# Building an attention mask with 99 indirect stores to device memory in place of one-hot matmuls

## The diff under test

The three PSUM banks, the one-hot tables and their matmuls go. Three tables of 384x384 float32 are laid out in device memory: the first is filled with a large number (on the diagonal -8 times the fourth weight), the others with zeros. VectorE still compares the keys of each chunk, and turns the result into a cell number that is out of bounds for an edge that loses within its chunk. GpSimd then issues 99 indirect stores of 128 elements of four bytes, one for each chunk, in turn into the three tables; a store waits for the store before it into the same table. The host orders the chunks so that a later table wins over an earlier one. GpSimd fetches the three tables, and VectorE merges them with six predicated copies after the first iteration of stage 2. The mask has its sign turned, and the scores subtract it.

```diff
@@ sync
+            sp.wait_ge(first_made, NT + 1)
+            sp.dma_start(tables[0].rearrange("(n p m) o -> p n (m o)", n=NT, p=P), first_table[:]).then_inc(tables_set, 16)
+            for t in range(1, TABLES):
+                sp.dma_start(tables[t].rearrange("(n p m) o -> p n (m o)", n=NT, p=P), zeros[:]).then_inc(tables_set, 16)
...
@@ gpsimd
+            pool.wait_ge(tables_set, 16 * TABLES)
+            pool.wait_ge(values_made, 1)
+            for c in range(CH):
+                t, s = c % TABLES, c // TABLES
+                if c % CPI == 0:
+                    pool.wait_ge(cells_made, c // CPI + 1)
+                if s:
+                    pool.wait_ge(scattered[t], 16 * s)
+                g.indirect_dma_start(out=tables[t], out_offset=bass.IndirectOffsetOnAxis(ap=cell[:, c:c + 1], axis=0),
+                                     in_=value[:, c:c + 1], in_offset=None, bounds_check=N * N - 1,
+                                     oob_is_err=False).then_inc(scattered[t], 16)
+            for t, dest in enumerate((mask_n, *table_sb)):
+                pool.wait_ge(scattered[t], 16 * CPT)
+                g.dma_start(dest[:], tables[t].rearrange("(n p m) o -> p n (m o)", n=NT, p=P)).then_inc(table_in[t], 16)
...
@@ vector
+                    at = bass.ds(block * CPI, n)
+                    v.scalar_tensor_tensor(out=cell[:, at], in0=later_n[:, 0:n], scalar=LOSER, in1=key_col[:, at],
+                                           op0=ALU.mult, op1=ALU.add).then_inc(cells_made, 1)
-
-            def hot(col, c):
-
-                slot = col % 4 if isinstance(col, int) else (CPI0 + c) % 4
-                wait(dve, hot_used, col - 3)
-                v.tensor_scalar(src_hot[:, slot], nodes[:], cols_f[:, 0, bass.ds(col, 1)], None, ALU.is_equal)
-                v.tensor_scalar(dst_hot[:, slot], nodes[:], cols_f[:, 1, bass.ds(col, 1)], value[:, c:c + 1],
-                                ALU.is_equal, ALU.mult).then_inc(hot_made, 1)
...
+            def make_mask(n):
+                for t in range(1, TABLES):
+                    dve.wait_ge(table_in[t - 1], 16)
+                    dve.wait_ge(table_in[t], 16)
+                    ins = v.copy_predicated(mask_n[:, n], table_sb[t - 1][:, n].bitcast(I32), table_sb[t - 1][:, n])
+                    if t < TABLES - 1:
                         step(ins)
                     else:
                         ins.then_inc(mask_made[n], 1)
...
             stage2(0, True, False)
-            make_mask(1, range(2, ETYPES))
+            for n in range(NT):
+                make_mask(n)
             with dve.Fori(1, PAIRS) as i:
                 stage2(i, True, True)
...
@@ tensor
-            def scatter(col, c, first=False):
-
-                slot = col % 4 if isinstance(col, int) else (CPI0 + c) % 4
-                pe.wait_ge(hot_made, col + 1)
-                for n in range(NT):
-                    ins = t_.matmul(bank[BANK_MASK + n][:, 0:N], src_hot[:, slot, n * P:(n + 1) * P],
-                                    dst_hot[:, slot], start=first, stop=False)
-                ins.then_inc(hot_used, 1)
...
+            with pe.Fori(1, KO) as i:
+                for j in range(3):
+                    project1(i, j)
```

More of the change, by code:

```diff
@@ L42 @@
 CPI = 16
-CPI0 = 3
-SPLIT = (range(0, 8), range(8, 12), range(12, 16))
+TABLES = 3
+CPT = CH // TABLES
+LOSER = float(1 << 18)
 COMPARED = (range(0, 5), range(5, 11), range(11, 16))
-GROUP_A = CPI0 + 3 * CPI
 ETYPES = 4
 EPS = 1e-5
-NEG = -3.0e38
-EXP_BASE = 20
+UNSET = 3.0e38
+SIGN = -(1 << 31)
 WO_BY_POOL = (3, 4, 6, 7)
@@ L110, in gnn_ffn_kernel @@
         ew_s = sb("ew_s", [P, 5, ETYPES], F32, early)
-        src_hot = sb("src_hot", [P, 4, N], BF16, edges)
-        dst_hot = sb("dst_hot", [P, 4, N], BF16, edges)
-        nodes = sb("nodes", [P, N], F16, edges)
+        ew_n = sb("ew_n", [P, 3, ETYPES], F32, early)
         later = sb("later", [P, P], F32, edges)
[L116 to L119, removed]
+        off_diag = sb("off_diag", [P, P], F32, edges)
+        on_diag = sb("on_diag", [P, P], F32, edges)
         rows_i = sb("rows_i", [CH, 2, P], I32, edges)
@@ L122, in gnn_ffn_kernel @@
         cols_i = sb("cols_i", [P, 3, CH], I32, edges)
-        cols_f = sb("cols_f", [P, 2, CH], F32, edges)
         key_col = sb("key_col", [P, CH], F32, edges)
-        expo = sb("expo", [P, NT, N], I32, edges)
-        ebase = sb("ebase", [P, CH], I32, edges)
-        etmp = sb("etmp", [P, 2, CH], I32, edges)
+        codes = sb("codes", [P, 2, CH], I32, edges)
+        picked = sb("picked", [P, CH], F32, edges)
         later_n = sb("later_n", [P, CPI], F32, edges)
-        value = sb("value", [P, CPI], F32, edges)
+        first_table = sb("first_table", [P, NT, N], F32, edges)
+        zeros = sb("zeros", [P, NT, N], F32, edges)
+        cell = sb("cell", [P, CH], I32, edges)
+        value = sb("value", [P, CH], F32, edges)
+        table_sb = [sb(f"table_sb{t}", [P, NT, N], F32, edges) for t in range(1, TABLES)]
         edges.close()
@@ L155, in gnn_ffn_kernel @@
         key_dram = nc.dram_tensor("key_scratch", [CH * P], F32, kind="Internal").ap()
[L157 to L160, removed]
+        tables = [nc.dram_tensor(f"mask_table{t}", [N * N, 1], F32, kind="Internal").ap() for t in range(TABLES)]
+        key_bc = probs[:, 0:6, :].rearrange("p a b -> p (a b)")
         x_in = [sem(f"x_in{n}") for n in range(NT)]
@@ L179, in gnn_ffn_kernel @@
         gamma_done = sem("gamma_done")
[L180 to L183, removed]
+        keys_used, cells_made, values_made = sem("keys_used"), sem("cells_made"), sem("values_made")
+        ew_made, first_made = sem("ew_made"), sem("first_made")
+        tables_set = sem("tables_set")
+        scattered = [sem(f"scattered{t}") for t in range(TABLES)]
+        table_in = [sem(f"table_in{t}") for t in range(TABLES)]
         mask_made = [sem(f"mask_made{n}") for n in range(NT)]
@@ L200, in gnn_ffn_kernel @@
         b2_in = sem("b2_in")
-        b2_added, diag_made = sem("b2_added"), sem("diag_made")
+        b2_added = sem("b2_added")
         scores_seen = sem("scores_seen")
-        bits_read, coded = sem("bits_read"), sem("coded")
-        p_pre, expo_read = sem("p_pre"), sem("expo_read")
+        p_pre = sem("p_pre")
         block = ctx.enter_context(nc.Block())
@@ L261, in _ @@
             iteration(0)
-            with sp.Fori(1, KO - 2) as i:
-                fetch_keys(i + 1)
+            with sp.Fori(1, CH // CPI) as i:
+                fetch_keys(i, CPI)
                 iteration(i)
-            with sp.Fori(KO - 2, KO + PAIRS) as i:
+            fetch_keys(CH // CPI, CH % CPI)
+            with sp.Fori(CH // CPI, KO + PAIRS) as i:
                 iteration(i)
@@ L310, in _ @@
                             pattern=[[1, P]], channel_multiplier=-1).then_inc(consts, 1)
[L311 to L328, removed]
             pcount = [0]
@@ L336, in step @@
                 pool.wait_ge(p_pre, pcount[0])
[L338 to L348, removed]
+            g.memset(zeros[:], 0.0).then_inc(first_made, 1)
@@ new lines, in _ @@
+            step(g.memset(first_table[:], UNSET))
+            pool.wait_ge(consts, 3)
+            step(g.tensor_scalar(off_diag[:], ident[:], 0.0, UNSET, ALU.is_equal, ALU.mult))
+            pool.wait_ge(ew_in, 16)
+            pool.wait_ge(a_pre, 3)
+            step(g.tensor_scalar(ew_n[:, 0], ew[:], 0.0, None, ALU.max))
+            step(g.tensor_tensor(ew_n[:, 1], ew_n[:, 0], ew_s[:, 2], ALU.add))
+            g.tensor_scalar(ew_n[:, 2], ew_n[:, 1], -8.0, None, ALU.mult).then_inc(ew_made, 1)
@@ new lines, in _ @@
+            pool.wait_ge(ew_made, 1)
+            step(g.tensor_scalar(on_diag[:], ident[:], ew_n[:, 2, ETYPES - 1:ETYPES], None, ALU.mult))
+            for n in range(NT):
+                g.tensor_tensor(first_table[:, n, n * P:(n + 1) * P], on_diag[:], off_diag[:],
+                                ALU.add).then_inc(first_made, 1)
+            for j in range(3):
+                pool.wait_ge(w_hi_made, j + 1)
+                g.tensor_tensor(w_lo[:, j], raw[:, j], w_hi[:, j].bitcast(F32), ALU.subtract).then_inc(w_lo_made, 1)
@@ L395, in _ @@
             root(0, slice(0, NT))
-            a.activation(ew_s[:, 4], ew_s[:, 0], ACT.Exp, scale=-1.0).then_inc(ew_exp, 1)
+            a.activation(ew_s[:, 3], ew_s[:, 0], ACT.Exp, scale=-1.0)
             def split_at(i, j):
@@ L612, in row_keys, with edge_keys, edge_values @@
                                        op0=ALU.mult, op1=ALU.add).then_inc(key_made, 1)
-            def edge_values():
-                dve.wait_ge(consts, 9)
+            def edge_keys():
                 dve.wait_ge(edges_in, 16)
-                v.tensor_copy(cols_f[:], cols_i[:, 0:2])
                 step(v.scalar_tensor_tensor(out=key_col[:], in0=cols_i[:, 0], scalar=float(N), in1=cols_i[:, 1],
                                             op0=ALU.mult, op1=ALU.add))
[L621 to L624, removed]
+            def edge_values():
```

(153 more changed lines are left out.)

34 lines of the change are left out of this document (12 added, 22 removed).

## The program it belongs to

```python
def _build_mask(edge_index, edge_type, edge_type_weights, dtype):
    src, dst = (edge_index[0], edge_index[1])
    w = jax.nn.softplus(edge_type_weights)
    mask = jnp.full((N, N), -jnp.inf, dtype=dtype)
    mask = mask.at[src, dst].set(w[edge_type - 1])
    diag = jnp.diagonal(mask)
    idx = jnp.arange(N)
    mask = mask.at[idx, idx].set(jnp.where(jnp.isneginf(diag), w[3], diag))
    return mask
q = x @ wq.T + bq
k = x @ wk.T + bk
v = x @ wv.T + bv
q2 = (q @ wiq.T + biq).reshape(N, H, D).transpose(1, 0, 2)
k2 = (k @ wik.T + bik).reshape(N, H, D).transpose(1, 0, 2)
v2 = (v @ wiv.T + biv).reshape(N, H, D).transpose(1, 0, 2)
scores = jnp.einsum('hnd,hmd->hnm', q2, k2) * scale + mask[None]
attn = jax.nn.softmax(scores, axis=-1)
out = jnp.einsum('hnm,hmd->hnd', attn, v2)
out = out.transpose(1, 0, 2).reshape(N, OUT_F)
x = x + (out @ wo.T + bo)
# then x + W2q @ relu(W1q @ layernorm(x) + b1) + b2, W1q and W2q rounded to -1, 0, 1
h = jax.nn.relu(jnp.einsum('bsd,fd->bsf', x, Wq1) + b1)
out = jnp.einsum('bsf,df->bsd', h, Wq2) + b2
```

## Baseline

| | before |
|---|---|
| median of 3 runs | 557.01 us |
| the profiled execution's span | 553.7 us |
| TensorE busy | 528.8 us (96%) |
| VectorE busy | 413.6 us (75%) |
| ScalarE busy | 326.7 us (59%) |
| GpSimd busy | 49.2 us (9%) |
| DMA, mean over the span | 195 GB/s |

### One profiled run, no edit

The page is one execution under the profiler, slowest core; times in us unless marked ns, Lnnn a source line. Parts: engine busy times, 40 slices in busy tenths (PEclk is TensorE's granted clock), DMA queues, the critical chain, the costliest instruction groups (busy, mean ns, idle before and its releaser), DMA issues.

```text
span 553.7 us, 10010 instructions
## 1 busy us (share of the span) xinstructions
PE 528.8 (96%) x3036; PEld 405.1 (73%) x3036; DVE 413.6 (75%) x1028; ACT 326.7 (59%) x493; POOL 49.2 (9%) x38
## 2 busy tenths in 40 slices
PE   1999999999999999999999999997999999999996
PEld 1888888788898899899899897875555555555553
DVE  5999989989879878778678678497656556556553
ACT  5536435237352887887786787513756656656652
POOL 2400000000017000000000003714000000000001
PEclk9999999999999999999999999999999999999999
DMA  5954853847674634624724734630655666665633
GB/s 189 375 197 194 339 218 123 338 172 308 218 254 154 265 113 159 260 93 172 265 80 186 265 95 145 217 115 0 219 197 191 218 194 194 215 198 193 218 123 114
DMA packets 29390, 107.73 MB, mean 195 GB/s; under 512 B 3190, under 2 KB 3644, under 8 KB 28604
## 3 DMA queue, kind: packets, MB, share of 16 engines
q1 hardware_dynamic: 29372, 107.51, 53.9%
HBM read 105.87 MB, written 1.62 MB: 194 GB/s over the span
## 4 chain that ended last, share of the span: by engine, by line
PE 83%; DVE 10%; DMA 2%; issue 2%; ACT 2%; POOL 0%; POOLq 0%; SPq 0%; DVEq 0%; ACTq 0%
PE bank L1256 15%; PE bank L1290 15%; PE bank L1044 14%; PE bank L1046 13%; PE bank L1045 13%; PE bank L1066 8%; PE bank L1166 3%; PE bank L1186 3%; DMA raw<-in_w_slabs 1%; DVE mask L804 1%; DVE probs L802 1%; DMA xs<-in_x 1%; DVE raw L641 1%; DVE w_lo L661 1%; DVE probs L828 1%
## 5 line engine op out<-in xcount | busy, mean ns | idle before, releaser
L956 DVE SCALAR_TENSOR_TENSOR tern<-stream,thr,sgn 128x1024 f16<-128x1024 f32 x64 | 81.5, 1314 | 20.6 <-PE bank L1290 20.4
L417 ACT ACTIVATE stream<-stream 128x2048 f32<-128x2048 f32 x32 | 61.2, 1913 | 54.3 <-DMA stream<-in_ffn_slabs 54.1
L1256 PE MATMUL bank<-h_hi,tern 128*128 128x384 f16 (+2 forms) x272 | 83.6, 317 | 2.6 <-DVE h_lo L976 2.6
L1256 PE MATMUL bank<-h_lo,tern 128*128 128x384 f16 (+2 forms) x272 | 83.6, 317 | 0.0
L1044 PE MATMUL bank<-qkv_hi,w_hi 128*128 128x384 f32 x192 | 68.9, 359 | 1.2 <-DVE qkv_lo L698 0.7
L550 ACT ACTIVATE sgn<-stream,thr 128x1024 f16<-128x1024 f32 x64 | 69.6, 1133 | 0.0
L1044 PE MATMUL bank<-hT_hi,w_hi 128*128 128x384 f32 x192 | 66.8, 348 | 1.2 <-DVE hT_lo L692 1.2
L1046 PE MATMUL bank<-qkv_hi,w_lo 128*128 128x384 f32 x192 | 64.7, 337 | 0.0
L1045 PE MATMUL bank<-qkv_lo,w_hi 128*128 128x384 f32 x192 | 64.6, 337 | 0.0
L1046 PE MATMUL bank<-hT_hi,w_lo 128*128 128x384 f32 x192 | 64.2, 335 | 0.0
L1045 PE MATMUL bank<-hT_lo,w_hi 128*128 128x384 f32 x192 | 64.2, 334 | 0.0
(11 more groups left out here) (159 smaller groups left out, 980.4 us busy)
## 6 DMA issues: line engine op xcount, KB each, us to landing
stream<-in_ffn_slabs SPq DMA_DIRECT2D x32, 1024.0 KB, 6.9
stream<-in_ffn_slabs SPq DMA_DIRECT2D x64, 512.0 KB, 4.1
raw<-in_w_slabs SPq DMA_DIRECT2D x56, 512.0 KB, 5.4
probs<-key_scratch SPq DMA_DIRECT2D x6, 1024.0 KB, 4.7
xs<-in_x SPq DMA_DIRECT2D x3, 512.0 KB, 4.9
out<-xs SPq DMA_DIRECT2D x6, 256.0 KB, 2.2
bor<-in_bo SPq DMA_DIRECT2D x1, 512.0 KB, 4.4
b2r<-in_b SPq DMA_DIRECT2D x1, 512.0 KB, 7.8
```

Source lines behind the costliest of these rows:

```text
L417: a.activation(flat, flat, ACT.Abs, accum_out=gacc[:, bass.ds(g, 1)]).then_inc(gamma_done, 1)
L956: v.scalar_tensor_tensor(out=tern[:, m, u], in0=stream[:, 2 * m + u], scalar=thr[:, m:m + 1], in1=sgn[:, m, u], op0=ALU.is_gt, op1=ALU.min ...
L1256: ins = t_.matmul(bank[BANK_HID + u][:, at], tern[:, 0, u, ko * P:(ko + 1) * P], h[:, ko, at], start=(ko == 0 and part == 0), stop=(ko == ...
```

## Expected

The prediction took GpSimd's chain of 99 stores to bound the kernel: from 32 us, 168 us of stores, then fetch and merges, mask near 210 us, 25 us late; 557 + 25 = 582 us, range 530 to 645 us.

## On the chip

The edit cost 6.6% of the run time.

The changed kernel took 594.08 us, the median of 4 runs (593.0 to 594.59), beside 557.19 us for the kernel before in the same series: a ratio of 1.0658, 95% interval 1.0636 to 1.068. It is 37 us slower. (The spans of the two profiled executions lie 39.1 us apart; they are single executions, and each kernel's own vary by 1 to 3 us.)

What follows compares the result with a forecast made beforehand.

Steps and rivals of the forecast that it cites:

- the likelier side: Whole kernel: slower by over 0.5%, chance 0.62, against 0.33 for faster by over 0.5% and 0.05 for within 0.5%.
- the gain of stage 1: Stage 1 without scatters: 13 to 14 us an iteration, so the first masked score could start some 45 us earlier.
- the time of one store: GpSimd's 99 stores, three in flight: 1.7 us each, an estimate, 168 us in all.
- Start and end of the chain: GpSimd's stores start near 32 us; after fetching and six merges the mask is ready near 210 us.
- Nothing behind gives it back: Stage 2: TensorE stops until the mask is there, 25 us later than before, and that loss stays to the end.
- the 512 us of the prediction's sum without a late mask: Whole kernel, if the mask is there by then: first masked score near 140 us, about 512 us in all.
- The other side: Stores of 1.1 us, mask near 150 us, TensorE waits about 10 us: 523 us; chance of faster 0.33.
- The break-even of 1.45 us: GpSimd's stores: at 1.45 us for each, the change would neither gain nor lose time.

## Afterwards

### Why the prediction was right

The measured 594.08 us lies in the range of 530 to 645 us and 12 us above the 582 us that was named; slower was the likelier side. The mechanism held: the stores keep the mask back and TensorE stands still for it. Two steps beside it did not: the gain of stage 1 was put three times too high, and a loss at the end of the kernel was not in the sum. That the time of one store came out so close was partly luck, as no row before the change had such a store.

**The main cause.** GpSimd needs 172.6 us for its 99 indirect stores, from 35.3 to 207.9 us, and the mask cannot be fetched and merged before the last has landed. The first masked score moves from 185.4 to 218.4 us, and TensorE stands still for 49.2 us in front of it. With the stores left out and all else kept the kernel took 541.79 us, 52 us less than the changed kernel and 15 us less than the kernel before.

**The time of one store, 1.7 us: measured 1.75 us.** The estimate divided a landing time of 2.2 to 6.9 us by the three in flight and put GpSimd's own issue, without a figure, on top. The parts are now known. GpSimd itself needs 1.27 us from one store to the next, of which 0.97 is the instruction, and most of this does not add to the wait for a landing but runs beside it. Beside the weight and key transfers the store lands in about 5 us, and GpSimd has to wait for the third one back: 44.3 us of waiting in all. So the 1.7 us that was named is near an average of two paces, 1.88 us for the first 76 stores and 1.27 us for the last 23, which the estimate did not have. With nine tables in place of three, and so nine stores in flight, those waits fell to 3.7 us, the pace to 1.38 us, and the kernel to 565.1 us. So of the 52 us that the stores cost, 29 come from too few stores in flight, and most of the other 23 from GpSimd's own pace and from what many stores leave at the end.

**Why the landing time grows.** It is 2.1 us after 178 us, when SyncE, whose queue issues the bulk transfers, is at rest, and 5.0 us at the median from 40 to 160 us. The cause is the bulk transfers: four stores from 85.3 to 89.1 us, with TensorE busy without a break and the transfer engines busy 0.05 of the time, land in 2.1 to 2.3 us, and the next four, with TensorE just as busy and the transfer engines at 0.82, in 5.4 to 5.9 us. The Trainium skill, "DMA: Bandwidth & Descriptors", section "Anatomy of one DMA — SWDGE (gpsimd) path", gives a fixed 2.0 us for a transfer that GpSimd issues, however small; by that rule the quiet stretch agrees, with 2.1 us, and the loaded one is 2.5 times as long. The same page says in "SWDGE vs HWDGE vs iDMA" that each transfer engine takes turns between the queues that feed it. That would lengthen a small store beside large transfers; the trace agrees as far as the two come together, but no run shows that it is this and not something else in the shared path.

**Start and end of the chain: 32 us and 210 us forecast, 35.3 and 218.4 measured.** The 210 us were for the mask, the 218.4 us are its first use, which follows at once. The start came 3 us late, the stores took 4.6 us longer (172.6 against 168), and from the last store to the first masked score there are 10.5 us against the 9.6 for fetching and merging. The difference is spread over all terms.

**Nothing behind gives it back: right, and more was lost.** Of the 12 us missing from the prediction the mask explains 8, and the end of the kernel, with 5.3 us, covers the rest. From the start of GpSimd's last addition the changed kernel needs 9.8 us to the end of the span, the kernel before 4.5 us. With one store in place of 99 it is 4.5 us again. The two terms also add up against the kernel without stores: its first masked score comes at 171.0 us, 47.4 us earlier, and 47.4 + 5.3 = 52.7 us, where 52.3 us were timed. This term was not in the sum.

**Stage 1 would give 45 us: wrong, 14 us came.** The prediction took an iteration of stage 1 without scatters as 13 to 14 us from TensorE's and VectorE's work and the bytes to be moved. It takes 18 to 19 us. Nothing is full in it: of 18 us TensorE is busy 14 to 15, VectorE 10 and the DMA engines 11. The SyncE queue waits for the last comparison of a block of keys before it fetches the next ones, and the next slabs are queued behind that wait; before the change the scatters filled the time. In the kernel without stores one such round is 18.7 us: 3 us to issue the transfers, 10.6 us until the last slab lands, and 5 us of ScalarE and VectorE up to the last comparison, while the transfer engines stand still for 6 us. With the keys fetched only once and no stores an iteration took 12.2 us and the kernel 509.96 us, close to the 512 us of the prediction's sum without a late mask. That edit took the wait and 5.4 MB of key transfers away together; by an estimate from the 415 GB/s of the loaded stretches the bytes are at most 13 of the 32 us gained. The step that failed is adding up busy time and bytes where a queue's order decides. It did little harm to the forecast, because the stores hid it: with that fast stage 1 and the stores in place the kernel took 591.55 us, 2.5 us less than the changed kernel, not 32.

**The other side, 523 us with stores of 1.1 us, was out of reach.** GpSimd's own 1.27 us is a floor under it, and even a mask in time would have met the slow stage 1 (541.79 us). The break-even of 1.45 us for each store was too generous as well: with nine in flight the stores came every 1.38 us and the kernel was still 1.4% slower than before, since the start 3 us late, the last landing (4.6 us), the fetch beside other traffic and the 5.3 us at the end come on top.

**The clock.** While TensorE stands still its granted clock falls to 0.50, the 1.2 GHz level, and it averages 0.89 in the first 25 us after the mask is there. The Trainium skill, "TensorE: Matmul & The Clock Gate", section "Part 1: The HAM clock gate", names that as one of its two levels and as the state of an idle engine; the trace agrees. It cost little: from the first masked score to the end the span is 374.4 us against 368.3 us before, and 5.3 of those 6.1 us are the end of the kernel. In stage 1 too the granted clock falls, to 0.81 to 0.91 over stretches of 18 us, and 72 matmuls that take 12.2 us at full clock keep TensorE busy for 14 to 15 us. In the kernel without stores no TensorE work stands on the chain that sets the 18.7 us of a round from 60 to 130 us, so nothing shows that this cost time there. The sum did not have the clock and did not need it.

### What to carry to other kernels

A long series of small dependent operations on an idle engine is not free because the engine is idle: multiply its pace by its count, add the start and the way back, and compare that with the moment at which the result is first needed. For indirect stores the pace is the larger of the engine's own issue (1.27 us here) and a round trip divided by the number in flight. Here that round trip is the landing under load, 5.0 to 5.7 us, and 0.76 us from the landing to the start of the next store, by three: 1.9 to 2.2 us, an estimate. Measured were 1.88 us with the changed kernel's transfers, which pause between blocks, and 2.2 us with denser ones. Take the landing time from a stretch with the same bulk transfers, not from a quiet one. And when work is taken off the busiest engine, look at who waits for whom in the queues that feed it, since the next limit can be an order of waits that no busy share shows.

### What the runs showed of the hardware that was not expected

- An indirect store of 128 elements of four bytes takes GpSimd 0.97 us at the median (a few took up to 2.03 us; the mean is 1.05) and 1.27 us from one to the next where it waits for no landing. It lands in 2.1 us when the bulk transfers are at rest, whether TensorE and VectorE are busy or not, and in 5 us beside them.
- A kernel with 99 of them spends 9.8 us from the start of GpSimd's last addition to the end of the span, one with a single one 4.5 us, the same as one with none. What happens in these 5.3 us the profile does not show; the transfer engines are idle for the last 6 us of the span.
